# Row 1's silu rebuilt from tanh and moved to other banks, its down matmuls one step later, an earlier gelu table load, and 11 warm-up matmuls instead of 14

## The chip, the cores and the metric

The kernel runs on one core of a Trainium2 chip. The metric is the device time of one execution, in microseconds (us). The engines are named as in the profile: PE is TensorE (matmuls), PEld its weight loads, DVE is VectorE, ACT is ScalarE, POOL is GpSimd, SP is SyncE, which issues most of the DMA transfers.

## What is computed

Eight sequences ("rows", b = 0 to 7) of 256 tokens with 128 channels each pass through two layers with a residual. Each row picks its own expert in the first layer and its own two experts in the second, beside one shared MLP:

```python
expert = argmax(cond_8[b])                                   # layer 0
up, gate = x @ W_up[expert].T + b_up, x @ W_gate[expert].T + b_gate
x = x + (silu(up) * gate) @ W_down[expert].T + b_down        # H = 256
...
w, sel = top_k(softmax(cond_8[b]), 2); w = w / w.sum()       # layer 1
mlp(x, g, u, d) = (gelu_tanh(x @ g) * (x @ u)) @ d           # H = 512
x = x + mlp(x, shared) + w[0] * mlp(x, expert sel[0]) + w[1] * mlp(x, expert sel[1])
```

## The kernel before

All activations lie transposed (channels on partitions), so a row is a 128x256 tile. Most matmuls are made three times over with operands split into a rounded part and the rest (`_hi` and `_lo`, type fp32r): hi by hi, lo by hi, hi by lo. The helper `product3` issues these three (lines L725, L726, L729), so six of them make one 128x512 bank. Every weight and activation that such a product reads is therefore first rounded (a cast, mostly on ACT, written to a `_hi` tile) and subtracted (mostly on POOL or DVE, written to a `_lo` tile). Only layer 0 of rows 0 and 1 runs on plain fp32 operands straight from the loaded tiles (`up0_first`, `gate0_first_rows`, `down0_first`: L748, L754, L764). One such fp32 matmul shows as two PE instructions in the trace.

Layer 1 of a row is six steps (s = 0 to 5), two for each of its three MLPs: the shared one first (k = 0), then the two experts (k = 1, 2). Step n of the whole kernel (n = 6 b + s) has an `up1` on PE (gate and up, twelve product3 instructions), a gelu on ACT, a product on DVE, a round on ACT (`round_h`, L470), a rest on DVE (`rest_h`, L665) and a `down1` on PE (six instructions) that reads the result. PE runs two steps ahead: up1 of step n + 2 stands before down1 of step n. Layer 0 of row b + 2 is woven into layer 1 of row b. There its silu is not ACT's Silu function, which needs another activation table than gelu, but x * (0.5 * tanh(0.5 * x) + 0.5): POOL halves the bias (`halve_bias`), ACT takes the tanh (`half_tanh`), POOL (for row 2, DVE) makes the sigmoid, and DVE multiplies (`silu`). Rows 0 and 1 use ACT's Silu instead, with gelu's table loaded after row 1 (L528).

Every engine runs its own list in the order in which it is written, and waits on semaphores. The eight PSUM banks are two for gates (`gate1_ps`), three for ups (`up1_ps`), `out1_ps`, `up0_ps` and `gate0_ps`. Rows 0 and 1 borrow banks of layer 1 for their layer 0: row 1's up lies in `gate1_ps[1]` and its gate in `up1_ps[2]`. That is why PE waits for row 1's silu before up1 of step 1, and for its product before up1 of step 2.

`APART` lists the steps n whose h tiles (`h_hi`, `h_lo`) are a separate pair (`h_hi_apart`, `h_lo_apart`), which lies at another address in SBUF, instead of the ring of three. `WARM` is the number of matmuls on zeros that PE issues before the first real one, which waits for row 0's expert weights (`w0_loaded[0]`) and row 0's x. SP issues the loads in a fixed order: expert weights of rows 0 and 1 (L275), the shared weights in two parts (L262), then the first expert of layer 1 for row 0 (L283), and so on.

Of the kernel before, what the change touches and what calls it, by code (L numbers as in the profile page):

```python
# [48 lines left out]
GATE_RING = 2  # L49
UP_RING = 3  # L50
LAG = 2
APART = (1, 5, 11, 23)
AHEAD = 2
assert STEPS % H_RING == 0 and STEPS % GATE_RING == 0 and STEPS % UP_RING == 0

# [7 lines left out]
W1_AT = {0: (2, 1, 0), 3: (1, 0, 1), 4: (2, 0, 1), 5: (1, 1, 1)}  # L63
X_AT = 2
X_PIECES = ((0, AHEAD), (AHEAD, AHEAD + 2), (AHEAD + 2, B))
WARM = 14
WEIGHTS_PAD, MOVING_PAD = 120, 48


def program(nc, x_t, cond, w0_packed, w1_packed, shared_packed, out_t):  # L70
    ctx = ExitStack()
    with ctx:
# [75 lines left out]
        def raw0(b):  # L148
            return w0_raw[b % W0_RING]
# [4 lines left out]

        def up0_at(b, c):

            if b == 0:
                return chunk((up0_ps, gate1_ps[0])[c], c)
            return chunk(gate1_ps[1] if b == 1 else up0_ps, c)

        def gate0_at(b, c):

            if b < AHEAD:
                return chunk(up1_ps[2] if b else (gate0_ps, up1_ps[1])[c], c)
            return chunk(gate0_ps, c)

        def out0_at(b):

# [148 lines left out]
        def _(pool):  # L317
# [39 lines left out]

            def sigmoid(b):

                pool.wait_ge(tanh0_done, b - AHEAD + 1)  # L360
                pool.wait_ge(silu0_done, b - AHEAD)
                nc.gpsimd.tensor_scalar(sigmoid0[:, :], tanh0[:, :], 0.5, 0.5, ALU.mult, ALU.add
                                        ).then_inc(sigmoid0_done, 1)

# [24 lines left out]
                        rest_x(b + AHEAD + 1)  # L389

            rest_shared(0)
            pool.wait_ge(shared_split[1], 1)
            rest_w1_first(0)
            rest_shared(2)
            rest_w1_first(1)
# [10 lines left out]
        def _(act):  # L406
# [29 lines left out]
            def silu(b):  # L436


                act.wait_ge(w0_loaded[b], 16)
                for c in range(C0):  # L440
                    act.wait_ge(up0_first_ready, C0 * b + (C0 if b else c + 1))
                    nc.scalar.activation(chunk(silu0[b], c), up0_at(b, c), ACT.Silu,  # L442
                                         bias=bias0(b, c)).then_inc(silu0_first, 1)

            def half_tanh(b):

                act.wait_ge(bias0_ready, b - AHEAD + 1)
                act.wait_ge(up0_ready, b - AHEAD + 1)
# [74 lines left out]
            act.wait_ge(zeroed, 1)  # L523
            nc.scalar.activation(table_out[:, 0:1], table_in[:, :], ACT.Silu)
            silu(0)
            round_shared(0)
            silu(1)
            nc.scalar.activation(table_out[:, 1:2], table_in[:, :], ACT.Gelu_apprx_tanh)  # L528
            round_w1_first(0)
            round_shared(2)  # L530
            gelu(0, 0)
# [7 lines left out]
        def _(dve):  # L539
# [23 lines left out]
            def round_shared(n):  # L563
                lo, hi = SHARED_PIECES[n]
                dve.wait_ge(shared_loaded[1], 16)
                nc.vector.tensor_copy(w1_hi[0][:, lo:hi], w1_raw[0][0][:, lo:hi]).then_inc(shared_hi_done[n], 1)

            def rest_shared(n):
                lo, hi = SHARED_PIECES[n]
                dve.wait_ge(shared_hi_done[n], 1)  # L570
# [21 lines left out]
                                                    SCALE, rw_t[:, :, :], ALU.mult, ALU.add))  # L592

            def sigmoid(b):
                dve.wait_ge(tanh0_done, b - AHEAD + 1)
                nc.vector.tensor_scalar(sigmoid0[:, :], tanh0[:, :], 0.5, 0.5, ALU.mult, ALU.add
                                        ).then_inc(sigmoid0_first, 1)
                dve.wait_ge(sigmoid0_first, 1)

            def silu(b):  # L600
                if b > AHEAD:
                    dve.wait_ge(sigmoid0_done, b - AHEAD)
                for c in range(C0):
                    ins = nc.vector.scalar_tensor_tensor(chunk(silu0[0], c), up0_at(b, c), bias0(b, c),
                                                         chunk(sigmoid0, c), ALU.add, ALU.mult)
                ins.then_inc(silu0_done, 1)

            def product0(b):

                if b >= AHEAD:  # L610
                    dve.wait_ge(gate0_ready, b - AHEAD + 1)
                    dve.wait_ge(silu0_done, b - AHEAD + 1)
                for c in range(C0):
                    if b < AHEAD:
                        dve.wait_ge(gate0_first, b * C0 + c + 1)
                        dve.wait_ge(silu0_first, b * C0 + c + 1)
                    nc.vector.scalar_tensor_tensor(chunk(h0_at(b), c), gate0_at(b, c), bias0(b, C0 + c),
                                                   chunk(silu0[b if b < AHEAD else 0], c),
                                                   ALU.add, ALU.mult).then_inc(h0_done, 1)

            def rest_h0(b):
# [86 lines left out]
            residual0(0)  # L708
            round_x1(0)
            rest_x1(0)  # L710
            round_shared(1)
            rest_shared(1)
            product0(1)
            product(0, 0, 0)
            layer1(0, 0, first=True)
# [6 lines left out]
        def _(pe):  # L722
# [20 lines left out]
            def up0_first(b):  # L743

                pe.wait_ge(w0_loaded[b], 16)
                for c in range(C0):
                    cols = slice(UP0 + c * P, UP0 + (c + 1) * P)
                    nc.tensor.matmul(up0_at(b, c), raw0(b)[:, cols], row(x, b), start=True, stop=True  # L748
                                     ).then_inc(up0_first_ready, 1)

            def gate0_first_rows(b):
                for c in range(C0):
# [40 lines left out]
            def up1(n, b, s, first=False):  # L793
# [52 lines left out]
            def layer1(b, first=False, with0=True, last=False):  # L846

                for s in range(STEPS):
                    ahead = s + LAG
                    if ahead < STEPS:  # L850
                        up1(b * STEPS + ahead, b, ahead)
                    elif not last:
                        up1((b + 1) * STEPS + ahead - STEPS, b + 1, ahead - STEPS)
                    down1(b * STEPS + s, b, s, first, HALF if last and s == STEPS - 1 else 1)
                    if s == UP_AT and with0:
                        up0(b + AHEAD)
                    if s == DOWN_AT and with0:
                        down0(b + AHEAD)
# [67 lines left out]
```

## Time and profile before

| | |
|---|---|
| median of 3 runs | 130.03 us (129.86 to 130.57) |
| profiled execution, its own time | 129.63 us |
| its span | 127.7 us |
| PE busy | 122.8 us, 96% of the span |
| ACT, DVE, POOL busy | 99.9, 90.7, 86.3 us |

The profiled execution's time is 1.9 us more than its span, and 0.40 us below the median. A line number such as L725 is the line of the kernel whose instruction it is. In the lists by time, "idle before <-" names what released the engine. PE's matmul ends are modelled, so the starts are the firmer numbers.

### The profile page before, as it was taken

How to read it: one execution, taken by the hardware profiler on the slowest of the kernel's cores; microseconds unless marked ns; L12 is line 12 of the kernel's file. 1: busy time of each engine (PE TensorE's matmuls, PEld its weight loads, DVE VectorE, ACT ScalarE, POOL GpSimd, SP SyncE). 2: the span in 40 equal slices, each digit the busy share in tenths (PEclk: the TensorE clock that was granted, in tenths of full speed). 3: DMA queues.
4: the chain of work that ended last, by engine and by line, in shares of the span. 5: the costliest groups of instructions: out<-in, count | busy, mean ns of one | idle time of the engine just before them, and what ended most of it. 6: DMA issues, size and time to landing. Idle time of an engine off the chain costs nothing.

```text
span 127.7 us, 2832 instructions
## 1 busy us (share of the span) xinstructions
PE 122.8 (96%) x1010; PEld 119.6 (94%) x1010; DVE 90.7 (71%) x177; ACT 99.9 (78%) x186; POOL 86.3 (68%) x74
## 2 busy tenths in 40 slices
PE   4999989999999999999999999999999999999991
PEld 4769889999999999999999999999999999999991
DVE  3547596799549976499539976499539975758591
ACT  4445999999779985999779985998769965985660
POOL 0003499999986995599776995599665972597000
PEclk9999999999999999999999999999999999999999
DMA  2599997197287017910595018500590010001001
GB/s 89 146 347 349 416 419 305 33 271 300 57 291 303 33 21 283 286 73 0 173 299 190 1 22 291 228 0 0 142 382 15 5 44 3 0 0 41 5 0 41
DMA packets 5502, 18.85 MB, mean 148 GB/s; under 512 B 752, under 2 KB 1776, under 8 KB 5488
## 3 DMA queue, kind: packets, MB, share of 16 engines
q1 hardware_dynamic: 5344, 18.41, 41.6%
q10 hardware_dynamic: 144, 0.26, 0.6%
q8 instruction: 8, 0.13, 0.5%
q14 instruction: 6, 0.05, 0.1%
HBM read 17.62 MB, written 1.05 MB: 146 GB/s over the span
## 4 chain that ended last, share of the span: by engine, by line
PE 90%; ACT 5%; DVE 2%; issue 1%; ACTq 0%; DVEq 0%
PE up_ps L725 10%; PE up_ps L726 10%; PE up_ps L729 10%; PE gate_ps L725 9%; PE gate_ps L726 9%; PE gate_ps L729 9%; PE out_ps L725 9%; PE out_ps L729 9%; PE out_ps L726 9%; PE out_ps L865 4%; ACT silu L442 1%; ACT L528 1%; PE out_ps L764 1%; ACT w_hi L513 1%; ACT gelu_h L463 1%; PE gate_ps L748 1%
## 5 line engine op out<-in xcount | busy, mean ns | idle before, releaser
L336 POOL TENSOR_TENSOR w_lo<-w_raw,w_hi 128x512 fp32r<-128x512 f32 (+1 forms) x31 | 56.4, 1844 | 10.7 <-ACT w_hi L434 10.4
L649 DVE SCALAR_TENSOR_TENSOR up_ps<-gelu_h,mix,up_ps 128x512 f32<-128x512 f32 x31 | 23.3, 753 | 23.2 <-PE up_ps L729 22.2
L463 ACT ACTIVATE gelu_h<-gate_ps 128x512 f32<-128x512 f32 (+1 forms) x49 | 28.8, 590 | 10.8 <-PE gate_ps L729 10.5
L725 PE MATMUL gate_ps<-x_hi,w_hi 128*128 128x256 f32 x107 | 29.8, 278 | 0.0
L726 PE MATMUL up_ps<-x_hi,w_lo 128*128 128x256 f32 x107 | 29.6, 276 | 0.0
L726 PE MATMUL gate_ps<-x_hi,w_lo 128*128 128x256 f32 x107 | 29.6, 276 | 0.0
L725 PE MATMUL up_ps<-x_hi,w_hi 128*128 128x256 f32 x107 | 29.6, 276 | 0.0
L729 PE MATMUL gate_ps<-x_lo,w_hi 128*128 128x256 f32 x107 | 29.6, 276 | 0.0
L729 PE MATMUL up_ps<-x_lo,w_hi 128*128 128x256 f32 x107 | 29.6, 276 | 0.0
L665 DVE TENSOR_TENSOR h_lo<-up_ps,h_hi 128x512 fp32r<-128x512 f32 x43 | 29.4, 684 | 0.1
L434 ACT CAST w_hi<-w_raw 128x512 fp32r<-128x512 f32 (+1 forms) x31 | 26.0, 844 | 2.1 <-PE out_ps L729 2.1
L470 ACT CAST h_hi<-up_ps 128x512 fp32r<-128x512 f32 x43 | 25.1, 583 | 0.4 <-DVE up_ps L649 0.4
L725 PE MATMUL out_ps<-h_hi,w_hi 128*128 128x256 f32 x88 | 24.5, 278 | 0.4 <-DVE h_lo L665 0.4
L729 PE MATMUL out_ps<-h_lo,w_hi 128*128 128x256 f32 x88 | 24.5, 278 | 0.0
L726 PE MATMUL out_ps<-h_hi,w_lo 128*128 128x256 f32 x88 | 24.3, 276 | 0.0
L725 PEld LDWEIGHTS gate_ps<-x_hi,w_hi 128*128 128x128 f32 x107 | 20.1, 188 | 0.6 <-POOL w_lo L342 0.4
L725 PEld LDWEIGHTS up_ps<-x_hi,w_hi 128*128 128x128 f32 x107 | 20.1, 188 | 0.0
L729 PEld LDWEIGHTS up_ps<-x_lo,w_hi 128*128 128x128 f32 x107 | 20.1, 188 | 0.0
L729 PEld LDWEIGHTS gate_ps<-x_lo,w_hi 128*128 128x128 f32 x107 | 20.1, 188 | 0.0
L726 PEld LDWEIGHTS up_ps<-x_hi,w_lo 128*128 128x128 f32 x107 | 20.1, 188 | 0.0
L726 PEld LDWEIGHTS gate_ps<-x_hi,w_lo 128*128 128x128 f32 x107 | 20.1, 188 | 0.0
L725 PEld LDWEIGHTS out_ps<-h_hi,w_hi 128*128 128x128 f32 x88 | 16.5, 188 | 0.7 <-issue 0.6
(103 smaller groups left out, 194.2 us busy)
## 6 DMA issues: line engine op xcount, KB each, us to landing
w_raw<-w SPq DMA_DIRECT2D x16, 768.0 KB, 5.7
w_raw<-w SPq DMA_DIRECT2D x8, 386.5 KB, 6.0
out_t<-x SPq DMA_DIRECT2D x8, 128.0 KB, 4.4
w_raw<-shared SPq DMA_DIRECT2D x1, 512.0 KB, 5.7
x<-x_t SPq DMA_DIRECT2D x1, 512.0 KB, 8.5
x<-x_t ACTq DMA_DIRECT2D x1, 256.0 KB, 2.5
w_raw<-shared SPq DMA_DIRECT2D x1, 256.0 KB, 4.3
x<-x_t SPq DMA_DIRECT2D x1, 256.0 KB, 7.1
```

What stands on the lines that cost most here:

```text
L336: nc.gpsimd.tensor_tensor(w1_lo[k][:, lo:hi], w1_raw[k][odd][:, lo:hi], w1_hi[k][:, lo:hi].bitcast(F32), ALU.subtract).then_inc(w1_split[k ...
L434: nc.scalar.copy(w1_hi[k][:, lo:hi], w1_raw[k][odd][:, lo:hi]).then_inc(w1_hi_done, 1)
L442: nc.scalar.activation(chunk(silu0[b], c), up0_at(b, c), ACT.Silu, bias=bias0(b, c)).then_inc(silu0_first, 1)
L463: nc.scalar.activation(gelu_h[s % H_RING][:, cols], gate1_ps[s % GATE_RING][:, cols], ACT.Gelu_apprx_tanh).then_inc(gelu_done, 1)
L470: nc.scalar.copy(h_hi[slot(n)][:, cols], h_at(s, parts)[:, cols]).then_inc(h_hi_done, 1)
L513: nc.scalar.copy(w1_hi[1][:, lo:hi], w1_raw[1][0][:, lo:hi]).then_inc(w1_hi_first[n], 1)
L649: ins = nc.vector.scalar_tensor_tensor(h_at(s, parts)[:, cols], gelu_h[r][:, cols], mix[:, bass.ds(b * TOP_K + k - 1, 1)], up, ALU.mult, A ...
L665: nc.vector.tensor_tensor(h_lo[r][:, cols], h_at(s, parts)[:, cols], h_hi[r][:, cols].bitcast(F32), ALU.subtract).then_inc(h_lo_done, 1)
L725: nc.tensor.matmul(out, w_hi, m_hi, start=start, stop=False)
L726: nc.tensor.matmul(out, w_lo, m_hi, start=False, stop=False)
L729: return nc.tensor.matmul(out, w_hi, m_lo, start=False, stop=stop)
L865: nc.tensor.matmul(out1_ps[:, :], zeros_w[:, :], zeros_m[:, :], start=True, stop=True)
```

## The change

Five edits, all before or in the first steps of row 0's layer 1, except for the list of steps with their own tiles:

- Row 1's layer 0 now uses the banks `up0_ps` and `gate0_ps`, as rows 2 to 7 do. PE's waits for `silu0_first` ahead of step 1 and for `h0_done` in step 2 are gone.
- Row 1's silu is built as for rows 3 to 7: bias halved on POOL, tanh on ACT, sigmoid on POOL, product on DVE.
- `down0_first(1)` stands behind up1 of step 2 instead of behind up1 of step 1.
- Gelu's table is loaded right behind row 0's silu, ahead of the first cast of the shared weights. The second cast of the shared weights goes from DVE to ACT.
- `WARM` is 11 instead of 14, and `APART` is (5, 11, 23, 35) instead of (1, 5, 11, 23).

```diff
-APART = (1, 5, 11, 23)
+APART = (5, 11, 23, 35)
...
-WARM = 14
+WARM = 11
...
         def up0_at(b, c):
-            if b == 0:
-                return chunk((up0_ps, gate1_ps[0])[c], c)
-            return chunk(gate1_ps[1] if b == 1 else up0_ps, c)
+            return chunk((up0_ps, gate1_ps[0])[c] if b == 0 else up0_ps, c)
         def gate0_at(b, c):
-            if b < AHEAD:
-                return chunk(up1_ps[2] if b else (gate0_ps, up1_ps[1])[c], c)
-            return chunk(gate0_ps, c)
+            return chunk((gate0_ps, up1_ps[1])[c] if b == 0 else gate0_ps, c)
...
             rest_shared(0)
+            halve_bias(1)
             pool.wait_ge(shared_split[1], 1)
+            sigmoid(1)
             rest_w1_first(0)
...
             silu(0)
+            nc.scalar.activation(table_out[:, 1:2], table_in[:, :], ACT.Gelu_apprx_tanh)
             round_shared(0)
-            silu(1)
-            nc.scalar.activation(table_out[:, 1:2], table_in[:, :], ACT.Gelu_apprx_tanh)
+            round_shared(1)
+            half_tanh(1)
             round_w1_first(0)
...
             rest_x1(0)
-            round_shared(1)
             rest_shared(1)
+            silu(1)
             product0(1)
...
-                    if ready is up1_ready and n == UP_RING - 1:
-                        pe.wait_ge(h0_done, AHEAD * C0)
...
+                    if first and s == 0:
+                        down0_first(1)
                     down1(b * STEPS + s, b, s, first, HALF if last and s == STEPS - 1 else 1)
...
             up1(0, 0, 0, first=True)
-            pe.wait_ge(silu0_first, AHEAD * C0)
             up1(1, 0, 1)
-            down0_first(1)
             layer1(0, first=True)
```

On PE, the end of step 1's up1 and what follows it. Before (`up1_ps1` is step 1's up bank, `w1_hi1` the first expert's weights, L764 is `down0_first(1)`):

```order
L729 MATMUL up1_ps1<-x1_lo,w1_hi0 128x256
L764 MATMUL up0_ps<-h0_first1,w0_raw1 128x256 [waits h0_done] x2
L725 MATMUL gate1_ps0<-x1_hi,w1_hi1 128x256 [waits gelu_done,w1_first_split]
L726 MATMUL gate1_ps0<-x1_hi,w1_lo1 128x256
L729 MATMUL gate1_ps0<-x1_lo,w1_hi1 128x256
```

The same place after the change, with rows of step 2's up1 left out in the middle as they only repeat; its last ones and what follows:

```order
L726 MATMUL up1_ps1<-x1_lo,w1_hi0 128x256
L722 MATMUL gate1_ps0<-x1_hi,w1_hi1 128x256 [waits gelu_done,w1_first_split]
...
L722 MATMUL up1_ps2<-x1_hi,w1_hi1 128x256
L723 MATMUL up1_ps2<-x1_hi,w1_lo1 128x256
L726 MATMUL up1_ps2<-x1_lo,w1_hi1 128x256
L764 MATMUL up0_ps<-h0_first1,w0_raw1 128x256 [waits h0_done] x2
L722 MATMUL out1_ps<-h1_hi0,w1_hi0 128x256 [waits h_lo_done,shared_split2]
```

Row 1's two down matmuls have moved past the twelve of step 2, from before the wait for the first expert's split weights to behind it.

On ACT, from row 0's silu to the first cast of the first expert's weights (L513, later L512). Before:

```order
L442 ACTIVATE silu0_0<-gate1_ps0,w0_raw0 128x256 [waits up0_first_ready]
L518 CAST w1_hi0<-w1_raw0_0 128x512 [waits shared_loaded0]
L442 ACTIVATE silu0_1<-gate1_ps1,w0_raw1 128x256 [waits up0_first_ready,w0_loaded1]
L442 ACTIVATE silu0_1<-gate1_ps1,w0_raw1 128x256 [waits up0_first_ready]
L528 ACT_TABLE_LOAD
L528 ACTIVATE table_out<-table_in 128x1
L513 CAST w1_hi1<-w1_raw1_0 128x512 [waits w1_loaded1_0]
```

And after:

```order
L441 ACTIVATE silu0_0<-gate1_ps0,w0_raw0 128x256 [waits up0_first_ready]
L525 ACT_TABLE_LOAD
L525 ACTIVATE table_out<-table_in 128x1
L517 CAST w1_hi0<-w1_raw0_0 128x512 [waits shared_loaded0]
L517 CAST w1_hi0<-w1_raw0_0 128x512 [waits shared_loaded1]
L449 ACTIVATE tanh0<-up0_ps,half_bup0 128x256 [waits up0_ready,bias0_ready]
L449 ACTIVATE tanh0<-up0_ps,half_bup0 128x256
L512 CAST w1_hi1<-w1_raw1_0 128x512 [waits w1_loaded1_0]
```

The table load has moved ahead of the first shared cast, a second shared cast has come in, and the two tanh stand where the two silu and the table load stood.

On DVE, from the rest of row 0's x1 to step 0's product, after the change (before, a cast stood in the second place and one pair of L617 in the place of the two pairs):

```order
L635 TENSOR_TENSOR x1_lo<-x1,x1_hi 128x256 [waits x1_hi_done]
L566 TENSOR_TENSOR w1_lo0<-w1_raw0_0,w1_hi0 128x512 [waits shared_hi_done1]
L599 SCALAR_TENSOR_TENSOR silu0_1<-up0_ps,w0_raw1,sigmoid0 128x256 [waits sigmoid0_done]
L599 SCALAR_TENSOR_TENSOR silu0_1<-up0_ps,w0_raw1,sigmoid0 128x256
L614 SCALAR_TENSOR_TENSOR h0_first1<-gate0_ps,w0_raw1,silu0_1 128x256 [waits gate0_first,silu0_done]
L614 SCALAR_TENSOR_TENSOR h0_first1<-gate0_ps,w0_raw1,silu0_1 128x256 [waits gate0_first]
L650 TENSOR_TENSOR up1_ps0<-gelu_h1_0,up1_ps0 128x512 [waits gelu_done,up1_ready]
```

Step 0's product now stands behind four instructions that hang on POOL's sigmoid.

## Rows read from the trace of the kernel before

**Rows 1.** Busy time in three stretches: us, each engine's busy time (instructions), clock, DMA

```profile
22.88:24.30 1.42, 1.42 (x15) 1.42 (x14) 1.16 (x3) 1.42 (x5) 1.42 (x2) 1.00 0.00 0
44.31:45.71 1.40, 1.40 (x15) 1.40 (x13) 1.25 (x3) 1.09 (x3) 1.40 (x2) 1.00 0.00 0
45.71:72.91 27.20, 27.20 (x243) 27.20 (x241) 20.11 (x37) 23.31 (x45) 21.68 (x20) 1.00 0.47 156
```

**Rows 2.** The same view, weight loads alone, in two stretches of the warm-up

```profile
1.62:6.05 4.43, 3.50 (x11) 1.00 0.54 163
6.05:6.82 0.77, 0.62 (x4) 1.00 0.61 181
```

**Rows 3.** SP's issues by time: start us, duration us, what

```profile
3.50 1.49 SPq L275 DMA_DIRECT2D w_raw<-w  x2
5.03 0.91 SPq L262 DMA_DIRECT2D w_raw<-shared  x2
6.72 0.35 SPq L283 DMA_DIRECT2D w_raw<-w  x1
```

**Rows 4.** DMA from issue to landing, for the first or only issue: KB, us

```profile
w_raw<-w SPq DMA_DIRECT2D x1, 386.5 KB, 2.9
w_raw<-shared SPq DMA_DIRECT2D x1, 512.0 KB, 5.7
w_raw<-w SPq DMA_DIRECT2D x1, 768.0 KB, 6.9
```

**Rows 5.** PE and its weight loads by time, start to step 3's down

```profile
6.82 0.19 PEld L748 LDWEIGHTS up_ps<-x,w_raw 128*128 128x128 f32 x1
11.64 0.19 PEld L735 LDWEIGHTS gate_ps<-x_hi,w_hi 128*128 128x128 f32 x1
14.68 1.02 PE L764 MATMUL up_ps<-h_first,w_raw 128*128 128x256 f32 x4
15.72 0.19 PEld L725 LDWEIGHTS gate_ps<-x_hi,w_hi 128*128 128x128 f32 x1 [0.41 <-POOL w_lo L342]
17.80 0.36 PE L725 MATMUL out_ps<-h_hi,w_hi 128*128 128x256 f32 x1 [0.44 <-DVE h_lo L665]
22.19 0.19 PEld L725 LDWEIGHTS gate_ps<-x_hi,w_hi 128*128 128x128 f32 x1 [0.20 <-POOL w_lo L336]
25.89 0.19 PEld L725 LDWEIGHTS out_ps<-h_hi,w_hi 128*128 128x128 f32 x1
```

**Rows 6.** ACT by time

```profile
7.75 0.47 ACT L442 ACTIVATE silu<-up_ps,w_raw 128x256 f32<-128x256 f32 x1 [0.98 <-PE up_ps L748]
9.36 0.62 ACT L518 CAST w_hi<-w_raw 128x512 fp32r<-128x512 f32 x1 [0.78 <-DMA w_raw<-shared]
11.25 0.84 ACT L442 ACTIVATE silu<-gate_ps,w_raw 128x256 f32<-128x256 f32 x2 [1.27 <-PE gate_ps L748]
12.11 1.28 ACT L528 ACT_TABLE_LOAD   x1
13.62 0.62 ACT L513 CAST w_hi<-w_raw 128x512 fp32r<-128x512 f32 x1
```

**Rows 7.** POOL by time

```profile
10.06 1.27 POOL L330 TENSOR_TENSOR w_lo<-w_raw,w_hi 128x512 fp32r<-128x512 f32 x1 [9.63 <-ACT w_hi L518]
14.39 1.28 POOL L342 TENSOR_TENSOR w_lo<-w_raw,w_hi 128x512 fp32r<-128x512 f32 x1 [3.06 <-ACT w_hi L513]
18.13 0.39 POOL L355 TENSOR_SCALAR half_bup<-w_raw 128x2 f32<-128x2 f32 x1
37.45 0.62 POOL L362 TENSOR_SCALAR sigmoid<-tanh 128x512 f32<-128x512 f32 x1
```

**Rows 8.** DVE by time

```profile
12.92 0.87 DVE L617 SCALAR_TENSOR_TENSOR h_first<-up_ps,w_raw,silu 128x256 f32<-128x256 f32 x2
15.36 0.70 DVE L653 TENSOR_TENSOR up_ps<-gelu_h,up_ps 128x512 f32<-128x512 f32 x1 [1.57 <-ACT gelu_h L463]
25.15 0.68 DVE L665 TENSOR_TENSOR h_lo<-up_ps,h_hi 128x512 fp32r<-128x512 f32 x1
```

More of the change, by code:

```diff
@@ L358, in sigmoid @@
             def sigmoid(b):
-                pool.wait_ge(tanh0_done, b - AHEAD + 1)
-                pool.wait_ge(silu0_done, b - AHEAD)
+                pool.wait_ge(tanh0_done, b)
+                if b > AHEAD:
+                    pool.wait_ge(silu0_done, b - 1)
                 nc.gpsimd.tensor_scalar(sigmoid0[:, :], tanh0[:, :], 0.5, 0.5, ALU.mult, ALU.add
@@ L440, in silu @@
                 for c in range(C0):
-                    act.wait_ge(up0_first_ready, C0 * b + (C0 if b else c + 1))
+                    act.wait_ge(up0_first_ready, c + 1)
                     nc.scalar.activation(chunk(silu0[b], c), up0_at(b, c), ACT.Silu,
@@ L445, in half_tanh @@
             def half_tanh(b):
-                act.wait_ge(bias0_ready, b - AHEAD + 1)
-                act.wait_ge(up0_ready, b - AHEAD + 1)
+                act.wait_ge(bias0_ready, b)
+                act.wait_ge(up0_ready, b)
                 for c in range(C0):
@@ L561, in _ @@
                                     ALU.subtract).then_inc(top_d_done, 1)
[L563 to L566, printed above, removed]
             def rest_shared(n):
@@ L594, in sigmoid @@
             def sigmoid(b):
-                dve.wait_ge(tanh0_done, b - AHEAD + 1)
+                dve.wait_ge(tanh0_done, b)
                 nc.vector.tensor_scalar(sigmoid0[:, :], tanh0[:, :], 0.5, 0.5, ALU.mult, ALU.add
@@ L600, in silu @@
             def silu(b):
-                if b > AHEAD:
-                    dve.wait_ge(sigmoid0_done, b - AHEAD)
+                if b != AHEAD:
+                    dve.wait_ge(sigmoid0_done, b - (b > AHEAD))
                 for c in range(C0):
-                    ins = nc.vector.scalar_tensor_tensor(chunk(silu0[0], c), up0_at(b, c), bias0(b, c),
+                    ins = nc.vector.scalar_tensor_tensor(chunk(silu0[b == 1], c), up0_at(b, c), bias0(b, c),
                                                          chunk(sigmoid0, c), ALU.add, ALU.mult)
@@ L608, in product0 @@
             def product0(b):
+                if b:
+                    dve.wait_ge(silu0_done, b)
                 if b >= AHEAD:
                     dve.wait_ge(gate0_ready, b - AHEAD + 1)
-                    dve.wait_ge(silu0_done, b - AHEAD + 1)
                 for c in range(C0):
@@ L615, in product0 @@
                         dve.wait_ge(gate0_first, b * C0 + c + 1)
-                        dve.wait_ge(silu0_first, b * C0 + c + 1)
+                    if b == 0:
+                        dve.wait_ge(silu0_first, c + 1)
                     nc.vector.scalar_tensor_tensor(chunk(h0_at(b), c), gate0_at(b, c), bias0(b, C0 + c),
-                                                   chunk(silu0[b if b < AHEAD else 0], c),
+                                                   chunk(silu0[b == 1], c),
                                                    ALU.add, ALU.mult).then_inc(h0_done, 1)
@@ L747, in up0_first @@
                     cols = slice(UP0 + c * P, UP0 + (c + 1) * P)
-                    nc.tensor.matmul(up0_at(b, c), raw0(b)[:, cols], row(x, b), start=True, stop=True
-                                     ).then_inc(up0_first_ready, 1)
+                    last = nc.tensor.matmul(up0_at(b, c), raw0(b)[:, cols], row(x, b), start=True, stop=True)
+                    if b == 0:
+                        last.then_inc(up0_first_ready, 1)
+                if b:
+                    last.then_inc(up0_ready, 1)
             def gate0_first_rows(b):
```

## The prediction

> **What bounds the kernel now.** I first read the busy time by stretches. From 45.71 to 72.91 us PE and its weight loads are busy throughout: 240 loads start in 27.20 us, one each 0.1133 us [rows 1]. That stretch is typical of everything after about 26 us, so a change of the early steps moves the end only by what it does to the last moment at which PE still waits. Then I read PE by time up to there. After the first products it waits for other engines before step 2 (the load at 15.72 sat idle 0.41 us for POOL's rest of the first expert's weights), before step 0's down (17.80, for DVE's rest of h), before step 4 (22.19, idle 0.20 for POOL's rest of the second expert) and before step 3's down, at 25.89, just behind DVE's rest of h, which ends at 25.15 + 0.68 = 25.83 [rows 5, 8]. After 25.89 nothing holds it. So the question is what the change does to two chains: POOL's, from the first expert's weights to step 4, and that of ACT and DVE to step 3's down.
>
> Where do these start? ACT's cast of the first expert's weights (L513) begins at 13.62 [rows 6]. The load that it needs was issued at 6.72 and took 6.9 us: 13.62 as well [rows 3, 4]. Before that cast ACT had its table load (12.11) and a short activation, and was done just then. So ACT and the DMA are level at 13.62, and freeing ACT alone brings nothing there. That is the pivot of this prediction.
>
> **Part 1: 11 warm-ups.** Eleven weight loads fill 1.62 to 6.05; the last three and the first real one start between 6.05 and 6.82, the real one at 6.82 [rows 2, 5]. Row 0's expert weights land at 3.50 + 2.9 = 6.40 [rows 3, 4]. Without the three, PE starts at about 6.43: 0.39 us earlier, and some 0.1 more since no warm-up is left in the array. I take 0.45 (bounds 0.3 and 0.55). Row 0's silu then starts at 7.30 instead of 7.75 [rows 6], and its pair (0.84, as row 1's pair [rows 6]) ends at 8.14.
>
> **Part 2: the table load there.** From the start of the table load to the start of the next cast it took 13.62 - 12.11 = 1.51 us, 1.28 of them the load [rows 6]. Moved, it runs from 8.16, and the first shared cast starts at 9.67. Before, it started at 9.36, released by its DMA [rows 6]. So it is 0.31 later. POOL's rest follows 0.08 behind the cast's end and takes 1.27 [rows 6, 7]: 9.67 + 0.62 + 0.08 + 1.27 = 11.64 instead of 11.33. PE's step 0 needs it and can load at 11.69. It loaded at 11.64 before, since then PE itself came only that early [rows 5]. So the whole gain of part 1 is spent here: PE stands idle for half a microsecond and starts step 0 at the same time, give or take 0.1.
>
> The Trainium skill ("ScalarE: Activation LUTs", What ACT_TABLE_LOAD costs) puts a switch of table at 2.66 us, a load of 1.28 and a drain of 1.38. The row agrees on the load and shows no drain: 1.51 from load to cast, a 0.2 us activation included. By the page's sum the cast would come at about 11.0 instead of 9.67; that is the slow rival below.
>
> **Part 3: row 1's silu.** Removed: ACT's pair of silu, 0.84 us [rows 6]. Added: a halved bias on POOL (at most 0.39), a pair of tanh on ACT (0.84 by the silu pair of the same shape), a sigmoid on POOL (0.62), a pair of silu products on DVE (0.87, as the pair of h products), and on ACT the second shared cast (0.62 by the first); DVE loses that cast [rows 6, 7, 8]. The second shared piece lands at 5.03 + half of 0.91 + 5.7, about 11.2 [rows 3, 4], so its cast ends at about 11.85 and hides behind the wait for the bias. The bias is ready at 11.64 + 0.39 = 12.03, tanh runs from 12.08 to 12.92, the sigmoid (0.1 for each handover to POOL, 0.05 otherwise) from 13.02 to 13.64, DVE's two pairs from 13.69 to 14.56 and from 14.60 to 15.47; the next DVE instruction can overlap the last by 0.08 and start at 15.39. Step 0's product started at 15.36, released by gelu [rows 8]. So this chain lands level with the old one, between 0.1 early and 0.15 late. On ACT the tanh ends 0.7 us before the first expert's weights land; on POOL the sigmoid ends at 13.64, 0.75 before the rest at 14.39 [rows 7]. Both are covered; if the cover went, each 0.1 us past it would move the chains by as much.
>
> **Part 4: row 1's down behind step 2's up.** The two fp32 matmuls took PE from 14.68 to about 15.54; then it waited until 15.72 for POOL [rows 5]. Now PE reaches that wait 0.86 us earlier and waits that much longer, since POOL's rest still starts at 14.39. Step 2 begins at 15.72 as before and ends at about 17.2. There stood a hole until 17.80; now the down fills it, to 17.2 + 0.86 = 18.06. Step 0's down starts there: 0.2 to 0.26 later. Steps 3 and row 2's up follow back to back, and reach the wait of 22.19 that much later, but that wait had 0.20 us of idle in it [rows 5]. So from 22.19 on PE stands as before, at most 0.06 late, and the wait at 25.89 swallows that, if DVE's chain is unmoved. The removed waits for silu0_first and h0_done cost nothing before: by the times above both semaphores had been set (12.09 and 13.79) when PE came to them [rows 6, 8].
>
> **Part 5: APART.** A step with its own tiles runs slower: twelve loads in 1.40 us against 1.36 at 0.1133 [rows 1]. Step 1's is removed, where PE's delay is absorbed anyway; step 35's is added where PE bounds: +0.04.
>
> **The sum.** 0 (parts 1 and 2) + 0 to 0.1, taken as 0.03 (part 3) + 0 (part 4) + 0.04 (part 5) = +0.07 on the profiled 129.63, so 129.70. The median stands 0.40 above the profiled execution; on that scale it is 130.10. Part 1's earlier start could leave step 0's product a little early instead; I say 130.05.
>
> **The rivals.**
> *Late silu chain (slower).* DVE must run silu and h of row 1 before step 0's product, and it has no slack. What makes the tanh late moves step 0's product, ACT's round behind it, and with ACT's list everything to step 3's down. It decides from about 0.1 us on, and reaches half a per cent when the chain is some 0.8 us late. For it: there is no reserve, and row 0's weights may land later than 6.40, with fewer warm-ups to hide it. Against it: parts 2 and 3 use times of the same instructions. If the table's place cost ACT another 1.15 us or more, tanh would start at 13.2, step 0's product at 16.5, and the end come 1.1 us late: 131.2. That is what the Trainium skill's drain ("ScalarE: Activation LUTs", What ACT_TABLE_LOAD costs) would do, and the trace speaks against it.
> *A slow pitch of PE (slower).* Behind the wait of 22.19, 12 loads take 1.42 us (0.1183 each), behind that of 25.89 the fast 0.1133 [rows 1, 5]. Nothing in the rows says which one a wait leaves behind. If the slow pitch stayed after 25.89, it would cost 0.005 us for each of some 860 loads, 4.3 us to the end; if the own tiles of step 5, 11 or 23 end it, 0.2, 0.8 or 2.5 us. Time about 130.9 at 0.8. The change alters every wait before, so the draw is a new one, with the same odds as before.
> *The early waits shrink (faster).* If the first expert's weights land earlier than 13.62 in most executions, only ACT's table load held the cast before, and the new order frees it: the waits at 22.19 and 25.89 (0.20 and 0.19) and the slow pitch between them (0.15) go, against +0.04. That is 0.5 us: 129.5. Against it: step 0's product still stands at 15.3 behind row 1's pairs, which lets only about 0.1 of it through on ACT's side.
> *The clock.* PE now idles half a microsecond before step 0 and one before step 2. The granted clock shows 1.00 there [rows 1, 2]; the first eleven warm-ups come one each 0.40 us, the last ones each 0.26, so 512 columns ran at 1.2 GHz first. Falling back for as long as the warm-up lasted (4.4 us) would cost 2.2 us: 132.3. The Trainium skill ("TensorE: Matmul & The Clock Gate", What you observe) says that the rise comes some 0.5 us earlier or later from run to run; whether eleven then suffice no row shows.
>
> **How the numbers follow.** Pinned, as summed: 0.66, within 129.75 to 130.4. Late silu chain: 0.10, half of it past half a per cent. Slow pitch: 0.09, mostly past it. Early waits shrink: 0.13, of which I give most to a gain over half a per cent once the spread of the runs is added. Clock: 0.02. Half a per cent, 0.65 us, is about what a measurement of this kernel can tell from no change. So faster 0.12, same 0.72, slower 0.16. The range runs from 129.45, the shrunken waits, to 130.85, most of the slow pitch and of a late chain; it leaves out some 0.15.
>
> **What would show it.** In the profile after: the first real weight load at about 6.43; the first shared cast at 9.6 to 9.7, right behind the table load; step 0's first load within 0.1 of 11.64, with PE idle before it; the cast of the first expert's weights still at 13.6, with ACT idle before it for its DMA; step 0's product on DVE at 15.3 to 15.45; row 1's down after 17.1; the load of step 4 at 22.19 and that of step 3's down at 25.9. I am wrong if the cast of 13.62 comes clearly earlier, if step 0's product is later than 15.6, or if the pitch after 26 us is not 0.1133.

## The result, and the profile after

| | before | after |
|---|---|---|
| median of 12 runs each, side by side | 129.85 us (129.47 to 130.57) | 130.59 us (130.18 to 131.26) |
| ratio to before | | 1.005, 95% interval 1.0033 to 1.0068 |
| profiled execution: its time, its span | 129.63, 127.7 us | 130.59, 128.7 us |

The change costs 0.74 us, about 0.6%. That is inside the range, but not the case forecast as the likeliest, which ended at 130.05.

PE's list first. Its weight loads by time, with the same columns as in [rows 5], in the profile after:

```profile
6.75 0.50 PEld L745 LDWEIGHTS up_ps<-x,w_raw 128*128 128x128 f32 x2 [0.79 <-issue]
7.34 0.49 PEld L745 LDWEIGHTS gate_ps<-x,w_raw 128*128 128x128 f32 x2
7.86 0.41 PEld L754 LDWEIGHTS gate_ps<-x,w_raw 128*128 128x128 f32 x2
...
12.55 0.19 PEld L732 LDWEIGHTS gate_ps<-x_hi,w_hi 128*128 128x128 f32 x1 [0.77 <-issue]
...
15.76 0.19 PEld L722 LDWEIGHTS gate_ps<-x_hi,w_hi 128*128 128x128 f32 x1 [0.38 <-POOL w_lo L338]
...
18.33 0.19 PEld L722 LDWEIGHTS out_ps<-h_hi,w_hi 128*128 128x128 f32 x1 [0.46 <-issue]
...
22.76 0.19 PEld L722 LDWEIGHTS gate_ps<-x_hi,w_hi 128*128 128x128 f32 x1
...
26.46 0.19 PEld L722 LDWEIGHTS out_ps<-h_hi,w_hi 128*128 128x128 f32 x1 [0.22 <-DVE h_lo L662]
```

Against [rows 5]: the first real load 6.75 for 6.82, step 0 12.55 for 11.64, step 2 15.76 for 15.72, step 0's down 18.33 for 17.80, step 4 22.76 for 22.19, step 3's down 26.46 for 25.89. So step 2, which hangs on the first expert's weights, is where it was, and the last wait of all is 0.57 us late. The last row names what held it there: DVE's rest of h, still the releaser as before.

ACT by time, for [rows 6]:

```profile
7.91 0.47 ACT L441 ACTIVATE silu<-up_ps,w_raw 128x256 f32<-128x256 f32 x1 [1.09 <-PE up_ps L745]
8.77 1.28 ACT L525 ACT_TABLE_LOAD   x1
10.45 0.62 ACT L517 CAST w_hi<-w_raw 128x512 fp32r<-128x512 f32 x1 [0.19 <-DMA w_raw<-shared]
11.71 0.62 ACT L517 CAST w_hi<-w_raw 128x512 fp32r<-128x512 f32 x1 [0.64 <-DMA w_raw<-shared]
12.82 0.84 ACT L449 ACTIVATE tanh<-up_ps,half_bup 128x256 f32<-128x256 f32 x2 [0.50 <-POOL half_bup L351]
13.63 0.62 ACT L512 CAST w_hi<-w_raw 128x512 fp32r<-128x512 f32 x1
...
16.90 0.59 ACT L469 CAST h_hi<-up_ps 128x512 fp32r<-128x512 f32 x1 [0.63 <-DVE up_ps L650]
```

The releasers in brackets tell the story. The first shared cast waited for its DMA, not for the table, though by 0.19 us only: row 0's silu had come at 7.91, and so the table load and the short activation behind it were over at 10.26. The tanh waited 0.50 us for the bias. The first expert's cast stands at 13.63 as at 13.62, but now without any idle time: the tanh has used up all of it.

POOL, for [rows 7], and behind it DVE, for [rows 8], both by time:

```profile
11.15 1.29 POOL L326 TENSOR_TENSOR w_lo<-w_raw,w_hi 128x512 fp32r<-128x512 f32 x1 [10.71 <-ACT w_hi L517]
12.40 0.39 POOL L351 TENSOR_SCALAR half_bup<-w_raw 128x2 f32<-128x2 f32 x1
13.82 0.62 POOL L359 TENSOR_SCALAR sigmoid<-tanh 128x512 f32<-128x512 f32 x1 [1.03 <-ACT tanh L449]
```

```profile
14.48 0.88 DVE L599 SCALAR_TENSOR_TENSOR silu<-up_ps,w_raw,sigmoid 128x256 f32<-128x256 f32 x2 [1.16 <-POOL sigmoid L359]
15.39 0.88 DVE L614 SCALAR_TENSOR_TENSOR h_first<-gate_ps,w_raw,silu 128x256 f32<-128x256 f32 x2
16.18 1.28 DVE L650 TENSOR_TENSOR up_ps<-gelu_h,up_ps 128x512 f32<-128x512 f32 x2
```

The halved bias needs only row 1's expert weights and takes 0.39 us, but it stands in POOL's list behind the rest of the first shared piece, which ran from 11.15 to 12.44. So the bias came at 12.79, tanh at 12.82, and step 0's product at 16.18 instead of 15.36. ACT's round of step 0's h, which this product releases, came at 16.90, and everything in ACT's list moved with it.

The transfers of the first microseconds, for [rows 4] (KB, us from issue to landing; the first two rows are of after, the third of before, for the same 256 KB piece of the shared weights as the second):

```profile
w_raw<-w SPq DMA_DIRECT2D x1, 386.5 KB, 3.1
w_raw<-shared SPq DMA_DIRECT2D x1, 256.0 KB, 5.4
```

```profile
w_raw<-shared SPq DMA_DIRECT2D x1, 256.0 KB, 4.3
```

The same instruction on the same queue, issued at 5.03 in both, landed at 9.33 before and at 10.43 after. The chain of work of the profile after goes straight through it (start us, us, what):

```profile
5.03 5.39 DMA w_raw<-shared
10.45 0.63 ACT w_hi L517
11.15 1.29 POOL w_lo L326
12.43 0.36 POOL half_bup L351
12.82 0.85 ACT tanh L449 x2
13.82 0.62 POOL sigmoid L359
14.44 1.27 POOL w_lo L338
15.76 0.38 PE gate_ps L722
```

The chain's last two rows are not where the time went: POOL's rest of the first expert's weights starts at 14.41 (14.39 before) and step 2 at 15.76 (15.72). The loss took the other branch behind the sigmoid, DVE's silu and h of row 1, and step 0's product at 16.18.

Behind 26.46 the profiled execution loses some more. Weight loads in four stretches (us, busy time with the count, clock, DMA share, GB/s):

```profile
27.14:30.54 3.40, 3.40 (x31) 1.00 0.87 296
35.34:45.93 10.59, 10.59 (x92) 1.00 0.55 197
46.63:73.83 27.20, 27.20 (x241) 1.00 0.46 156
102.43:103.83 1.40, 1.40 (x13) 1.00 0.00 0
```

In the first stretch 30 loads start, one each 0.1133 us; in the second 90, one each 0.1177; in the third 240 at 0.1133 again. The granted clock reads 1.00 in all. The second stretch begins in row 3's layer 0 and ends with step 11, which has its own tiles. Counted from load to load between 33 and 47.5 us, it costs 0.36 us more than before. The fourth stretch is step 35 with its own tiles: 12 loads in 1.40 instead of 1.36.

So for the profiled execution: 0.57 at the last wait + 0.36 slow pitch + 0.04 own tiles = 0.97, against 130.59 - 129.63 = 0.96.

### The profile page after: what moved, and what is told of

Its sections match the earlier page's. It is cut to its first block, busy times and chain, and to the rows that moved or that the text cites. A ratio compares the mean times of both kernels' runs of the same rounds, so it can differ in the third digit from the quotient of the medians.

```text
span 128.7 us, 2828 instructions
## 1 busy us (share of the span) xinstructions
PE 123.4 (96%) x1007; PEld 119.4 (93%) x1007; DVE 91.5 (71%) x178; ACT 100.4 (78%) x187; POOL 87.3 (68%) x76
## 4 chain that ended last, share of the span: by engine, by line
PE 86%; DMA 5%; POOL 3%; SPq 2%; ACT 1%; issue 1%; DVE 1%; POOLq 0%
PE up_ps L726 10%; PE up_ps L722 10%; PE up_ps L723 10%; PE gate_ps L722 10%; PE gate_ps L726 9%; PE gate_ps L723 9%; PE out_ps L722 9%; PE out_ps L726 9%; PE out_ps L723 8%; DMA w_raw<-shared 4%; DMA route_sb<-cond 1%; POOL w_lo L326 1%; POOL w_lo L338 1%; SPq L269 1%; PE up_ps L764 1%
```

## The experiments

Each run is given by its median, the median of the kernel before measured beside it, and the ratio with its 95% interval. "Product" is the start of step 0's product on DVE, "last wait" the start of step 3's down on PE.

**The bias out of the queue.** One line of POOL's list moved, in the kernel after:

```diff
-            rest_shared(0)
             halve_bias(1)
+            rest_shared(0)
             pool.wait_ge(shared_split[1], 1)
```

> The changed kernel, but POOL halves row 1's bias ahead of the rest of the first shared piece, so the tanh no longer waits for POOL. Late-chain theory: in the changed kernel the chain shared load, cast, POOL's rest, bias, tanh, sigmoid, silu moved DVE's product of step 0 from 15.36 to 16.18 and the end by about 0.55 us. Without the bias in it the tanh can start as soon as the second shared cast is over (about 12.25 instead of 12.82), so the product of step 0 comes at 15.6 to 15.7, step 3's down at about 26.0 instead of 26.46, and the time is 0.3 to 0.5 below the changed kernel: near 130.2. Pitch theory (the loss is PE's slow pitch later on): the product of step 0 moves but the time stays within 0.15 of 130.59 unless the slow stretch happens to be gone. Clock theory (first matmuls too slow with 11 warm-ups): no change.

Measured: 129.78 us, before 129.87, ratio 0.9984 (0.9966 to 1.0001). ACT by time:

```profile
10.72 0.62 ACT L517 CAST w_hi<-w_raw 128x512 fp32r<-128x512 f32 x1 [0.81 <-DMA w_raw<-shared]
11.99 0.62 ACT L517 CAST w_hi<-w_raw 128x512 fp32r<-128x512 f32 x1 [0.65 <-DMA w_raw<-shared]
12.52 0.83 ACT L449 ACTIVATE tanh<-up_ps,half_bup 128x256 f32<-128x256 f32 x2
```

And POOL, where the bias is now:

```profile
8.52 0.21 POOL L351 TENSOR_SCALAR half_bup<-w_raw 128x2 f32<-128x2 f32 x1 [8.09 <-DMA w_raw<-w]
```

The bias is ready at 8.73, as soon as row 1's expert weights are there. The tanh now follows the second cast without idle time, although both pieces landed later still (the first 5.7 us after its issue). Product 15.87, last wait 26.17. The chain of work no longer passes the shared piece but the first expert's weights:

```profile
6.71 7.19 DMA w_raw<-w
13.92 0.63 ACT w_hi L512
...
```

One line's place takes back the whole loss as far as the measurement can tell. The product still stands half a microsecond later than before in this profile, behind first-expert weights that landed 0.3 later than in it, and the median is level with before all the same.

**The bias, and the table behind the first cast.** The experiment above, and:

```diff
             silu(0)
-            nc.scalar.activation(table_out[:, 1:2], table_in[:, :], ACT.Gelu_apprx_tanh)
             round_shared(0)
+            nc.scalar.activation(table_out[:, 1:2], table_in[:, :], ACT.Gelu_apprx_tanh)
             round_shared(1)
```

> The changed kernel with the bias halved first on POOL and gelu's table loaded behind the first shared cast instead of ahead of it. Late-chain theory: ACT casts when its DMA lands (9.4 to 10.4), POOL's rest and PE's step 0 come up to 0.9 earlier, the tanh starts at about 12.3 or once the table is in, the product of step 0 at 15.4 to 15.7, and the time is 0.4 to 0.6 below the changed kernel, near that of the kernel before (129.85). Pitch theory: within 0.15 of the changed kernel. If the tanh is held by the second shared load (landing at about 11.7) and not by the bias or the table, this is no better than the bias alone.

Measured: 130.25 us, ratio 1.0025 (1.0004 to 1.0047): worse than with the table where the change put it. ACT by time:

```profile
10.32 0.62 ACT L517 CAST w_hi<-w_raw 128x512 fp32r<-128x512 f32 x1 [1.84 <-DMA w_raw<-shared]
10.96 1.28 ACT L526 ACT_TABLE_LOAD   x1
...
12.36 0.60 ACT L517 CAST w_hi<-w_raw 128x512 fp32r<-128x512 f32 x1
12.87 0.47 ACT L449 ACTIVATE tanh<-up_ps,half_bup 128x256 f32<-128x256 f32 x1
```

ACT idled 1.84 us for the DMA and then spent 1.28 on the table, which pushed the tanh back to 12.87 and the product to 16.23. In the kernel after, that load lies in the wait for the DMA and costs nothing. So the table's place is not the cause.

**14 warm-ups.** The kernel after with `WARM = 14`.

> The changed kernel with 14 warm-up matmuls instead of 11. Clock theory: with 11 the first real matmuls ran slow (two fp32 passes took 0.59 us, the next 0.52, against 0.45 in the kernel before), with 14 they run at the full clock and row 0's silu starts at 7.75 to 7.8 against 7.91, so the time is 0.1 to 0.2 lower. Late-chain theory as in the prediction, with 11 worth a start 0.4 earlier: 0.1 to 0.4 higher in executions in which row 0's weights land early. My expectation: the same within 0.15, since landing and clock cancel.

Measured: 130.30 us, ratio 1.004 (1.0012 to 1.0068). The first real load stands at 6.74 and row 0's silu at 7.55, 0.36 earlier than in the profile after, but the cast waits for its DMA until 10.6, the tanh comes at 12.80, the product at 16.16 and the last wait at 26.44. So the loss is there without the late start of row 0. The median is 0.29 us below that of the kernel after, with intervals that overlap (1.0033 to 1.0068 there), so a part of it may still hang on the warm-ups.

**11 warm-ups alone.** The kernel before with `WARM = 11`.

> The kernel before with 11 warm-up matmuls and nothing else. If the early start counts: row 0's silu starts up to 0.45 earlier, but the cast of the first expert's weights stays tied to its DMA (13.62), so the time stays within 0.15 of the kernel before. If the first matmuls run at the slow clock, silu starts at about 7.9 and the time is the same too, since ACT has slack before its shared cast; more than 0.2 slower would say that the warm-ups alone carry part of the loss.

Measured: 129.84 us, ratio 0.9991 (0.9974 to 1.0008). No effect. In its profile the first expert's weights happened to land after 6.5 us, the product stood at 15.02 and the last wait at 25.56.

**Banks and down alone.** The kernel before with row 1's banks moved, PE's two waits gone and the down one step later, its silu and table as before:

```diff
-            pe.wait_ge(silu0_first, AHEAD * C0)
             up1(1, 0, 1)
-            down0_first(1)
...
+                    if first and s == 0:
+                        down0_first(1)
```

> The kernel before with two parts of the change alone: row 1's up and gate in the banks of rows 2 to 7 (and PE's two waits gone), and its down behind step 2's up. Silu, table load, casts, warm-ups and own tiles as before. By the prediction's part 4 this costs nothing: PE waits 0.86 longer before step 2 and fills the hole before step 0's down. Expected 129.75 to 130.05. If the move of the down carries the loss, 130.3 or more.

Measured: 129.75 us (6 runs), ratio 0.9994 (0.9968 to 1.002). ACT by time:

```profile
10.54 0.62 ACT L514 CAST w_hi<-w_raw 128x512 fp32r<-128x512 f32 x1 [2.14 <-DMA w_raw<-shared]
11.06 0.84 ACT L438 ACTIVATE silu<-up_ps,w_raw 128x256 f32<-128x256 f32 x2
11.92 1.28 ACT L524 ACT_TABLE_LOAD   x1
...
13.71 0.62 ACT L509 CAST w_hi<-w_raw 128x512 fp32r<-128x512 f32 x1 [0.29 <-DMA w_raw<-w]
```

This is a late landing under the old order, 10.53 instead of 9.33. The silu and the table follow the cast, are done at 13.41, and ACT still waits 0.29 for the first expert's weights. Product 15.45, last wait 26.01. So the old order takes a landing 1.2 us later than in the profile of before without effect: the idle time that stood there behind the cast was its slack.

**The old own tiles.** The kernel after with `APART = (1, 5, 11, 23)`.

> The changed kernel with the old list of steps on their own tiles (1, 5, 11, 23 instead of 5, 11, 23, 35). By the prediction's part 5: 0.04 faster, not measurable. If the list carries part of the loss through the pitch: more than 0.2 apart from 130.59. In its profile I also look at the landing of the first shared piece: 9.3 and 9.4 in two kernels of the old order, 10.3 to 10.7 in four of the new; if that is by the program, it is late here too.

Measured: 130.59 us (6 runs), ratio 1.0058 (1.0034 to 1.0081), product 16.24, last wait 26.53. The list of own tiles is not the cause, and the late chain repeats.

**No own tiles.** The kernel before with `APART = ()`.

> The kernel before with no step on its own tiles. In four profiles of changed kernels PE left its last wait (near 26) at the slow pitch of 0.1183 and kept it until step 5, the first with its own tiles, whereupon it was fast. Theory that a step on its own tiles ends a slow pitch: without any, a slow pitch that is there at 26 stays, for up to 100 us, at 0.005 us for each of 860 loads, so executions differ by up to 4 us and the median is 0.5 to 4 us higher. Rival, that the pitch turns fast by itself with time: 0.1 to 0.2 faster than the kernel before, since four slower steps are gone.

Measured: 133.19 us, before 129.80. Five of its runs lie between 132.93 and 133.47 us and one at 129.61, so no ratio is given. Weight loads in one stretch of its profile, columns as above:

```profile
60.61:125.62 65.01, 65.01 (x553) 1.00 0.27 90
```

65.01 us for some 552 loads is 0.118 each, to the very end. The slow pitch was there from the last wait on, and without own tiles it stayed. The start of the profile matters too: this kernel is the one before in all that runs ahead of 11 us, and its first shared piece landed after 5.5 us, not 4.3.

**Tanh ahead of the second cast.** The first experiment, with the tanh directly behind the first cast and POOL's sigmoid ahead of its wait for the second piece:

```diff
             round_shared(0)
-            round_shared(1)
             half_tanh(1)
+            round_shared(1)
```

> The kernel with the bias first, and in it row 1's tanh ahead of the second shared cast on ACT, and POOL's sigmoid no longer behind the wait for the second shared split. Late-chain theory: the tanh starts when PE's up of row 1 is there and the table is in, near 11.3 instead of 12.5, the sigmoid ends at 12.7 to 13.4, DVE's product of step 0 is held by gelu alone (15.4 to 15.7 instead of 15.87), step 3's down starts at 25.8 to 26.1, and the time is 0.1 to 0.4 below the kernel with the bias first (129.78), so 129.4 to 129.7. If the loads that land late (the first expert's at 13.9 there) hold it instead, it is the same as that kernel.

Measured: 129.87 us (6 runs), before 129.80, ratio 1.0006 (0.9977 to 1.0034). The tanh starts at 11.05, the product at 15.34 and the last wait at 25.90, so in the profile the chain is back where it was before. Against the first experiment this brings nothing that can be measured.

**The shared piece earlier.** The kernel after with two loads exchanged on SP, the bias left where the change put it:

```diff
             load0(0)
-            load0(1)
             load_shared(0)
+            load0(1)
             load_shared(1)
```

> The changed kernel with the first part of the shared weights issued by SP ahead of row 1's expert weights instead of behind them. Landing theory: in the changed kernel row 1's silu hangs on this landing (10.4 in most executions) through cast, POOL's rest and bias, so a landing about 0.5 to 0.9 us earlier brings step 0's product from 16.2 to 15.4 to 15.8, step 3's down from 26.46 to 25.8 to 26.2, and the time to 129.9 to 130.3. Rival: ACT is held by its table load anyway (ready at 10.26 in the changed kernel), then at most 0.2 is gained: 130.4. If row 1's own weights then land too late for its up at 10.1, it is no gain at all.

Measured: 129.77 us, before 129.82, ratio 1.0001 (0.9983 to 1.0018). ACT by time:

```profile
8.58 1.28 ACT L525 ACT_TABLE_LOAD   x1
9.88 0.20 ACT L525 ACTIVATE table_out<-table_in 128x1 f32<-128x1 f32 x1
9.98 0.60 ACT L517 CAST w_hi<-w_raw 128x512 fp32r<-128x512 f32 x1
11.05 0.62 ACT L517 CAST w_hi<-w_raw 128x512 fp32r<-128x512 f32 x1 [0.47 <-DMA w_raw<-shared]
12.19 0.84 ACT L449 ACTIVATE tanh<-up_ps,half_bup 128x256 f32<-128x256 f32 x2 [0.51 <-POOL half_bup L351]
```

The cast now stands right behind the table, with no wait, as the prediction had it (9.67 there). The tanh still waits for the bias, but that is ready at 12.15. Product 15.59, last wait 25.88. The loss is gone again, by the other end of the same chain: two different cures for one cause.

**Own tiles at step 3.** The kernel before with `APART = (3, 7, 11, 23)`.

> The kernel before with own tiles at steps 3, 7, 11, 23 instead of 1, 5, 11, 23. Pitch theory: the slow pitch that most executions have from PE's last wait (26) to step 5 costs 0.16 to 0.18; with own tiles in step 3's down, which follows that wait directly, it ends there: 0.1 to 0.15 below the kernel before, about 129.7, and the profile shows the fast pitch from 26.6 on. If own tiles only work later or the slow pitch comes back before step 7, the same as before or slower.

Measured: 129.76 us, ratio 0.9999 (0.9986 to 1.0011). In its profile the pitch is 0.11 right behind the last wait, but the median does not move.

**All that seemed to help.** The experiment with the tanh first, with 14 warm-ups and own tiles at steps 3, 7, 11 and 23.

> The version that the runs point to: the changed kernel with the bias halved first, the tanh ahead of the second shared cast, the sigmoid not behind the shared split, 14 warm-ups, and own tiles at steps 3, 7, 11, 23. From the 129.87 of the version without the last two: the fast pitch from 26.6 on is worth 0.15, 14 warm-ups take away the slow first matmuls that some executions show. Expected 129.6 to 129.8, level with or slightly below the kernel before; more than 0.3 below it is not to be had, since the first expert's weights land at 13.6 in all.

Measured: 129.75 us, ratio 0.9989 (0.997 to 1.0007). Last wait 25.92. No version beats the kernel before: those that keep the silu chain short start the first expert's cast between 13.4 and 13.9, when its weights are there, and that is the pivot the prediction named. The expectation for this run took that landing as 13.6 in all; over the thirteen profiles it lies between 13.2 and 13.9.

## Why the prediction was right or wrong

The time fell in the range, but by the rival *late silu chain*, to which I gave 0.10, and not by the pinned case with its 0.66, whose upper bound of 130.4 it passed. The sum forecast a change of 0.07 us, the measured one 0.74. Two of the signs of being wrong that the prediction listed came: step 0's product later than 15.6 (16.18), and a pitch other than 0.1133 behind 26 us (0.1177 from 35 us on). The 0.40 us that it added for the median over the profile was drawn from three runs; twelve runs give 0.22, and this too moved its figures up towards the result by luck.

**What bounds the kernel: held.** The time is set at the last wait of PE, released by DVE's rest of h. In ten of the thirteen profiles the profiled time is the last wait + 103.6 to 103.9 us. The others are the two with the slow pitch from 35 us (after, and banks and down alone: 104.1) and the kernel without own tiles (107.4). The cast at 13.62 stayed (13.63).

Two limits set that last wait. In every profile it stands 12.25 to 12.31 us behind the first expert's cast or 10.27 to 10.30 behind step 0's product, whichever is later; with the bias first the two are level. The kernel before is on the cast (13.62 + 12.27 = 25.89), and the kernel after on the product (16.18 + 10.28 = 26.46); by its cast alone it would stand at 25.9.

**Part 1: failed in its size.** I wrote 0.45 earlier for row 0's silu; it was 0.16 later, at 7.91 instead of the 7.30 forecast. Two terms were off. Row 0's weights landed 3.1 us after their issue instead of 2.9 [rows 4], so the first load stood at 6.75, not 6.43. In all twelve later profiles, with 11 or 14 warm-ups, it stands between 6.65 and 6.84, waiting for this transfer. And the first two pairs of loads took 0.50 and 0.49 us where the next pair took 0.41, because TensorE still ran at the lower of its two levels, 1.2 GHz. A view prints a granted clock of 1.00 also where the trace has no record of the clock, so the 1.00 of [rows 2] says nothing of the warm-ups up to 6.05. The record itself begins, at full clock, at 7.50 us in the profile after, just when the loads come up to pace, and at 6.16 in that of before, where the warm-ups pass from one each 0.43 us to one each 0.23. A slow first pair came in 3 of 7 profiles with 11 warm-ups (in one of them for the first pair alone) and in none of 6 with 14. 11 warm-ups under the old order measured 0.9991, so there it did not reach the end; under the new order it did count in the profile after, as part 2 shows.

**Part 2: failed; with part 1 it is the step that decided.** I had the first shared cast at 9.67, released by the table load. It came at 10.45, released by its DMA. The landing of 9.33 was read from one execution and treated as fixed. In twelve profiles with SP's order unchanged, this piece landed 5.3 to 5.7 us after its issue in nine, and 4.3 to 4.6 in three. The profile of before was one of the three. Of the 0.78 us, part 1 alone had made up 0.59 in the profile after, since ACT was ready for the cast at 10.26 and not at 9.67; the transfer, landing at 10.43, covered this and added 0.19. That the transfer is enough by itself is seen with 14 warm-ups: there ACT was ready at 9.90, the cast waited until 10.62, and the product stood at 16.16. Put into my own sum, a landing of 10.43 gives 10.45 + 0.62 + 0.08 + 1.27 + 0.39 = 12.81 for the bias, and the tanh stood at 12.82.

The table load itself cost what I took from [rows 6], or less: in the profile with the shared piece earlier, 1.40 us from its start to the next cast (I had 1.51). The drain of the Trainium skill ("ScalarE: Activation LUTs", What ACT_TABLE_LOAD costs) does not appear: 8.58 + 1.28 = 9.86, and the next activation starts at 9.88.

**Part 3: durations right, start wrong.** From tanh to product I had 3.31 us; it took 3.36. But the tanh started 0.74 late, at 12.82 instead of 12.08: 0.78 from the cast, next to nothing from the rest. Here I also named the missing reserve and then did not price it: in this chain four instructions of POOL and ACT stand between one transfer and step 0's product, and the halved bias is among them only because it is written behind POOL's wait. The sum took 0.03 for this part. It measured 0.57 at the last wait, of 0.82 at the product: in the kernel before the product was 0.25 us ahead of the point from which it sets the last wait, and that much was absorbed.

**Part 4: held.** Step 2 at 15.76 for 15.72, the down behind it, and 0.9994 for this part alone. Step 0's down came at 18.33 instead of 18.06, which belongs to the late h.

**Part 5: held.** 12 loads in 1.40 us at step 35, +0.04; restoring the list left 130.59.

**The sum.** The 0.03 of part 3 was the mis-sized term: 0.57 in its place gives 129.63 + 0.57 + 0.04 = 130.24, and the slow pitch of 0.36 gives the profile's 130.6. Whether the 0.36 is in the median too is not shown: with the old own tiles the median is 130.59 as well, and that profile has no slow stretch there. On the medians, 129.85 + 0.57 + 0.04 = 130.46 leaves 0.13 of the measured 130.59 without an account. The kernel with the bias first measured 0.81 below the kernel after, more than the chain's 0.57, and in its profile the last wait is only 0.29 lower, since its first expert's weights landed late. So the cause is shown by the medians; its exact size in one execution is not.

**The rivals.** *Late silu chain*: came. I tied it mostly to a costly table. A late transfer made it, in the profile after together with the late row 0, which the rival also names. *Slow pitch*: a piece of it came, 0.36 us from 35 us to step 11, a place that I had not named. It is no mark of the change: the experiment with banks and down alone had the same piece (0.42 instead of 0.05 between 33 and 47.5 us) and a median level with before. *Early waits shrink*: did not come; the cast stayed pinned. *The clock*: a small piece came. After 11 warm-ups it could rise late, and in the profile after it did so at 7.50 us, as said under part 1. From there on it read 1.00, and the gaps of PE before steps 0 and 2 cost nothing behind them.

**What stays open.** Why the first shared piece lands early or late. In the profile after the transfers moved 309 GB/s between 7 and 8 us, in that of before 362. The kernel without own tiles is the same program up to there and had a late landing, so the program alone does not fix it. But all three early ones have the old silu order (three of five, none of seven with the new one). Whether that is more than a draw, these runs can't say, and so no profile shows the change with an early landing; the nearest is the shared piece issued earlier, which brought the time back. Nor do they say what starts the slow pitch at 35.3 to 35.6 us.

## What to carry to other kernels

A landing time read from one profile is a draw: before a new chain is hung on a transfer, price it at a landing one microsecond later, above all where ACT or DVE idle behind it now, since that idle time may be the slack. When an instruction is added to an engine's list, ask what the one ahead of it waits for: a short instruction whose input is there already (here 0.39 us of halved bias) belongs ahead of such a wait, and moving this one line brought 130.59 back to 129.78. And a clock of 1.00 in a view of the first microseconds is to be checked against the pace of the matmuls.

## What the runs showed of the hardware

- The same 256 KB transfer, issued at 5.03 us while both rows' expert weights were still on their way, took 4.3 to 4.6 us in three executions and 5.3 to 5.7 in nine.
- Back-to-back products of 256 columns start one each 0.1133 us or one each 0.118, at a granted clock of 1.00 either way. The slower pace held for 65 us without a pause and cost 3.4 us (133.2 against 129.8). Once PE ran without waits, it ended at a step whose h tiles lie elsewhere in SBUF in all eight profiles that had both, and in the one without such a step it never did. Before the last wait it also comes and goes at PE's waits, as at that of 25.89 in the profile of before (one each 0.118 ahead of it, 0.1133 from 26.5 us on). Both paces in one profile, that with the bias first, on either side of step 5's own tiles: 36 loads in 4.23 us (0.1175 each) behind the last wait, and the fast pace after step 5.

```profile
26.17:30.40 4.23, 4.23 (x36) 1.00 0.97 320
```

- Behind the same eleven warm-ups TensorE was not always at full clock. Weight loads by time, first in the profile after and then in that with the bias first:

```profile
1.61 4.34 PEld L865 LDWEIGHTS out_ps<-zeros_m,zeros_w 128*128 128x128 f32 x11 [1.61 <-DVE zeros_m L542]
```

```profile
1.61 3.97 PEld L865 LDWEIGHTS out_ps<-zeros_m,zeros_w 128*128 128x128 f32 x11 [1.61 <-DVE zeros_m L542]
6.75 0.30 PEld L745 LDWEIGHTS up_ps<-x,w_raw 128*128 128x128 f32 x2 [1.16 <-issue]
```

The eleven took 4.34 and 3.97 us, and the first two real loads 0.50 and 0.30. In the first of the two the trace's record of the clock begins, at full clock, at 7.50 us, behind warm-ups of 512 columns that start one each 0.43 us to the last (1.2 GHz) and 0.79 us without a load. In the second it begins at 5.09, where the last warm-ups already come closer together. In ten profiles it begins between 5.09 and 6.16 us, in two (after, and after with the old own tiles) at 7.50 and 7.54, and in one there is no record. The Trainium skill ("TensorE: Matmul & The Clock Gate", What you observe) has the rise come up to half a microsecond earlier or later from run to run. The ten profiles agree; the two at 7.5 us lie outside that.
